# Three scalings of each resolvent step from VectorE to ScalarE, steps at every second unit, and the kernel's largest entry without GpSimd

### Which function is being tuned?

```python
def _s4_kernel(Lambda, p, q, B, Ct, step, L):          # L = 1024, 64 states
    Omega = jnp.exp(-2j * jnp.pi * (jnp.arange(L) / L))
    g = 2.0 / step * ((1.0 - Omega) / (1.0 + Omega))
    c = 2.0 / (1.0 + Omega)
    denom = g[:, None] - Lambda[None, :]
    cauchy = lambda v: (v[None, :] / denom).sum(-1)
    k00, k01 = cauchy(Ct.conj() * B), cauchy(Ct.conj() * p)
    k10, k11 = cauchy(q.conj() * B), cauchy(q.conj() * p)
    at_roots = c * (k00 - k01 * (1.0 / (1.0 + k11)) * k10)
    return jnp.fft.ifft(at_roots, L).real
...
y = irfft(rfft(xn, n=2*L) * rfft(K, n=2*L), n=2*L)[..., :L] + D[0] * xn
...
g, u = xn @ Wg.T, xn @ Wu.T          # 2752 columns each, dequantized 4-bit weights
h = silu(g) * u
out = x + y + h @ Wd.T
```

### What was edited?

The first three operations of each resolvent step, products of a table and one number per partition, become `scale_angles` on ScalarE; the other seven stay on VectorE. The eight steps stand at units 6, 8, ..., 20 instead of 8 to 15, and what follows them moves to later units: roots 22, columns 24, rows 26, scale 29. `partition_all_reduce` on GpSimd is gone: VectorE takes the maximum and minimum of each of the eight rows, and one matmul on TensorE against a tile of ones spreads the result to all partitions. The loads of the table move with the steps.

```diff
...
         e = small("e", [P, 24, M8])
         kcol = small("kcol", [P, M8])
         zrow = small("zrow", [1, P])
-        kabs = small("kabs", [P, M8])
+        kend = small("kend", [M8, 2])
+        kdiag = small("kdiag", [M8, M8])
         kmx = small("kmx", [P, 1])
         ksc = small("ksc", [P, 3], i32)
         angle = small("angle", [P, 2, P])
...
         dve_order, pool_order, wzero_done, below_done = (sem(n) for n in ("dve_order", "pool_order", "wzero_done", "below_done"))
         step_done, cauchy_done, s4_read, dft_done, kzero_done, kt_done, krow_done = \
             (sem(n) for n in ("step_done", "cauchy_done", "s4_read", "dft_done", "kzero_done", "kt_done", "krow_done"))
-        resolvent_done, roots_done, kcol_done, kabs_done, kscale_done = \
-            (sem(n) for n in ("resolvent_done", "roots_done", "kcol_done", "kabs_done", "kscale_done"))
+        resolvent_done, roots_done, kcol_done, kscale_done, numer_done, scaled_done, kmax_done, kall_done = \
+            (sem(n) for n in ("resolvent_done", "roots_done", "kcol_done", "kscale_done", "numer_done", "scaled_done", "kmax_done",
+                                 "kall_done"))
         kpad_out, kshift_in, flip_in, flip_done, strip_hi, strip_done = \
             (sem(n) for n in ("kpad_out", "kshift_in", "flip_in", "flip_done", "strip_hi", "strip_done"))
         wd_in = [sem(f"wd_in{j}") for j in range(7)]
...
                 sp.dma_start(xc_d[p, blk, :, kh, :, :, :].rearrange("p a k s -> p (a k s)"),
                              xo[p][:, j, :, :, :].rearrange("p a k s -> p (a k s)")).then_inc(xc_out, 16)
 
-            def load_angle(n):
-
-                m = n - 8
+            def load_angle(m):
                 if m > 0:
                     sp.wait_ge(resolvent_done, m)
                 sp.dma_start(angle[:, :, :], angle_d[m:m + 1].broadcast_to((P, 2, P))).then_inc(angle_in, 16)
...
                 store_h(0, 1, j)
             for g in range(1, NG):
 
-                if g == 3:
-                    load_angle(12)
                 if g > 1:
                     for j in (S1, S2, S4):
                         store_h(g - 1, 0, j)
...
                     store_w(g - 2, T4)
                 load_gate(2 * g + 2)
 
-                if 2 <= g <= 3:
-                    load_angle(4 * g + 1)
                 store_h(g - 1, 1, S1)
+                if g <= 4:
+                    load_angle(2 * g - 2)
                 store_h(g - 1, 1, S2)
                 if g > 1:
                     store_w(g - 2, T3)
...
                 store_w(g - 1, B11)
                 store_h(g, 0, S3)
 
-                if 2 <= g <= 3:
-                    load_angle(4 * g + 2)
                 store_h(g, 1, A11)
                 load_down(g - 1, 1)
                 store_w(g - 1, B21)
                 load_gate(2 * g + 3)
                 store_h(g, 1, S3)
 
-                if 2 <= g <= 3:
-                    load_angle(4 * g + 3)
+                if g <= 4:
+                    load_angle(2 * g - 1)
                 store_h(g, 0, A12)
                 store_h(g, 0, A22)
                 if g < NG - 1:
...
                     load_tail(0, 0)
                 store_w(g - 1, B22)
                 if g == 1:
-                    load_angle(8)
                     sp.wait_ge(kzero_done, 1)
                     for n in range(2):
                         sp.dma_start(kpad[n:n + 1, 0:P], zrow[0:1, :]).then_inc(kpad_out, 16)
-                if g == 6:
+                if g == 7:
                     sp.wait_ge(krow_done, 1)
                     sp.dma_start(kpad[:, P:].rearrange("n (b a) -> b n a", b=M8), krow[:, :, :]).then_inc(kpad_out, 16)
 
...
                 w_low(2 * g + 2, T4)
                 c22(n + 3)
                 d_low(g - 1, B22)
-                if g == 5:
-                    pool.wait_ge(kcol_done, 1)
-                    pool.partition_all_reduce(kabs[:, :], kcol[:, :], P, bass.bass_isa.ReduceOp.absmax)\
-                        .then_inc(kabs_done, 1)
 
 
             for j in (S1, S2, S4):
...
                 if n >= 1:
                     act.wait_ge(hf_done, 2 * full_before(n) + 2)
                 act.activation(u3[:, :], px[n % 2][:, :], ACT.Copy).then_inc(snap_done, 1)
+
+            def scale_angles(n):
+
+                if n % 2 or not 6 <= n < 6 + 2 * M8:
+                    return
+                m = (n - 6) // 2
+                act.wait_ge(angle_in, 16 * (m + 1))
+                if m == 0:
+                    act.wait_ge(numer_done, 1)
+                else:
+                    act.wait_ge(resolvent_done, m)
+                if m >= 2:
+                    act.wait_ge(cauchy_done, m - 1)
+                re, im, res = s4w[:, 0, :], s4w[:, 1, :], s4w[:, 2 + m % 2, :]
+                co, si = angle[:, 0, :], angle[:, 1, :]
+                act.activation(re, co, ACT.Copy, scale=sc[:, 3:4])
+                act.activation(im, si, ACT.Copy, scale=sc[:, 2:3])
+                act.activation(res, co, ACT.Copy, scale=sc[:, 5:6]).then_inc(scaled_done, 1)
 
             def silu_first(n):
                 act.wait_ge(prod_done, products_before(n) + TURN_POS[1] + 1)
...
                     d_high(g - 2, T1)
                 w_high(2 * g + 1, B11)
                 snap_s5(n)
+                scale_angles(n)
                 h_high(g - 1, 1, A22)
                 w_high(2 * g + 1, B21)
                 snap_u2(n)
...
                 up_nibble(2 * g + 2)
                 w_high(2 * g + 2, B11)
                 snap_s5(n + 2)
+                scale_angles(n + 2)
                 w_high(2 * g + 2, B21)
                 d_high(g - 1, B21)
                 snap_u2(n + 2)
...
 
             def s4_steps(n):
 
-                if 9 <= n < 9 + M8:
-                    m = n - 9
+                if n % 2 and 7 <= n < 7 + 2 * M8:
+                    m = (n - 7) // 2
                     pe.wait_ge(resolvent_done, m + 1)
                     pe.matmul(pv[0][:, 8 * m:8 * m + 8], s4w[:, 2 + m % 2, :], vw[:, :], start=True, stop=True)\
                         .then_inc(cauchy_done, 1)
-                if n == 18:
+                if n == 23:
                     pe.wait_ge(roots_done, 1)
                     pe.wait_ge(tab_in, 48)
                     pe.matmul(pv[1][:, 0:2 * M8], dft[:, 0, :], e[:, 1:3, :], start=True, stop=False)
                     pe.matmul(pv[1][:, 0:2 * M8], dft[:, 1, :], e[:, 0:2, :], start=False, stop=True)\
                         .then_inc(dft_done, 1)
-                if n == 20:
+                if n == 25:
                     pe.wait_ge(kcol_done, 1)
                     pe.transpose(pv[0][0:M8, 0:P], kcol[:, :], ident[:, :]).then_inc(kt_done, 1)
+                if n == 28:
+
+                    pe.wait_ge(kmax_done, 1)
+                    pe.matmul(pv[1][:, 0:M8], angle[0:M8, 0, :], kdiag[:, :], start=True, stop=True).then_inc(kall_done, 1)
 
             for q in range(4):
                 for j in range(7):
...
                 dve.tensor_scalar(sc[0:NS, 5:6], par[0:NS, 0, 0:1], -1.0, None, ALU.mult)
                 dve.tensor_copy(sc[NS:P, 5:6], par[NS:P, 0, 1:2])
                 dve.memset(sc[0:NS, 6:7], 0.0)
-                link(dve.tensor_scalar(sc[NS:P, 6:7], sc[NS:P, 2:3], -1.0, None, ALU.mult))
+                dve.tensor_scalar(sc[NS:P, 6:7], sc[NS:P, 2:3], -1.0, None, ALU.mult).then_inc(numer_done, 1)
 
             def resolvent(m):
-                dve.wait_ge(angle_in, 16 * (m + 1))
-                if m >= 2:
-                    dve.wait_ge(cauchy_done, m - 1)
+                dve.wait_ge(numer_done, 1)
+                dve.wait_ge(scaled_done, m + 1)
                 re, im, res = s4w[:, 0, :], s4w[:, 1, :], s4w[:, 2 + m % 2, :]
                 co, si = angle[:, 0, :], angle[:, 1, :]
-                dve.tensor_scalar(re, co, sc[:, 3:4], None, ALU.mult)
-                dve.tensor_scalar(im, si, sc[:, 2:3], None, ALU.mult)
-                link(dve.tensor_scalar(res, co, sc[:, 5:6], None, ALU.mult))
                 dve.scalar_tensor_tensor(out=im, in0=co, scalar=sc[:, 4:5], in1=im, op0=ALU.mult, op1=ALU.add)
                 link(dve.scalar_tensor_tensor(out=res, in0=si, scalar=sc[:, 6:7], in1=res, op0=ALU.mult, op1=ALU.add))
                 dve.tensor_tensor(re, re, re, ALU.mult)
...
 
             def kernel_rows():
                 dve.wait_ge(kt_done, 1)
-                dve.tensor_copy(krow[:, :, :], pv[0][0:M8, 0:P].rearrange("b (a n) -> b n a", n=2)).then_inc(krow_done, 1)
+                rows = pv[0][0:M8, 0:P]
+                dve.tensor_copy(krow[:, :, :], rows.rearrange("b (a n) -> b n a", n=2)).then_inc(krow_done, 1)
+                dve.memset(angle[0:M8, 0, :], 1.0)
+                dve.tensor_reduce(kend[:, 0:1], rows, AX.X, ALU.max)
+                link(dve.tensor_reduce(kend[:, 1:2], rows, AX.X, ALU.min))
+                link(dve.scalar_tensor_tensor(out=kend[:, 0:1], in0=kend[:, 1:2], scalar=-1.0, in1=kend[:, 0:1],
```

(19 more changed lines are left out.)

### Where does the old version spend its time?

How to read it: one execution, slowest core, us unless ns; L and a number is a source line. 1 busy time by engine, 2 the same in 40 slices (tenths; PEclk the granted TensorE clock), 3 DMA queues, 4 the chain that set the end, 5 groups by cost and what they waited for, 6 DMA issues and landing times. The chain is left out here.

```text
span 1493.5 us, 17048 instructions
## 1 busy us (share of the span) xinstructions
PE 1333.8 (89%) x6299; PEld 630.9 (42%) x6299; DVE 957.6 (64%) x1057; ACT 457.3 (31%) x801; POOL 674.7 (45%) x484
## 2 busy tenths in 40 slices
PE   1557899988998999989999999449999999999998
PEld 1423444433443444434444444124444444444444
DVE  4744478899999898678898988535233332432341
ACT  3533444434444354444444543221000000000000
POOL 3642466766678688687978786341000000000000
PEclk9978999999999999999999999769999999999999
DMA  5301554343433344344444443779756236335431
GB/s 177 86 29 70 225 166 131 125 133 115 132 124 117 131 134 140 124 139 134 142 134 141 139 137 112 233 247 365 248 185 222 92 109 221 92 110 196 126 101 57
DMA packets 164646, 218.09 MB, mean 146 GB/s; under 512 B 41426, under 2 KB 121940, under 8 KB 162644
## 3 DMA queue, kind: packets, MB, share of 16 engines
q1 hardware_dynamic: 163988, 209.86, 42.8%
q10 hardware_dynamic: 576, 7.14, 1.4%
HBM read 139.64 MB, written 77.34 MB: 145 GB/s over the span
## 5 line engine op out<-in xcount | busy, mean ns | idle before, releaser
L1310 PE MATMUL px<-xo,wo 128*128 128x512 f16 x2016 | 473.9, 389 | 59.1 <-ACT py L960 30.2
L1310 PEld LDWEIGHTS px<-xo,wo 128*128 128x128 f16 x2016 | 200.1, 100 | 308.7 <-issue 26.5
L684 POOL TENSOR_TENSOR wo<-wf,wo 128x512 f16<-128x512 f32 x147 | 236.5, 1619 | 71.9 <-ACT wo L918 71.9
L703 POOL TENSOR_TENSOR hs<-hf,hs 128x512 f16<-128x512 f32 x154 | 210.8, 1375 | 103.2 <-ACT hs L953 96.1
L1394 PE MATMUL px<-wd,hr 128*128 128x512 f16 x1056 | 235.0, 382 | 10.7 <-DMA wd<-w_d 10.7
L1310 PE MATMUL pz<-xo,wo 128*128 128x512 f16 x1008 | 233.6, 382 | 0.0
L1394 PEld LDWEIGHTS px<-wd,hr 128*128 128x128 f16 x1056 | 102.6, 98 | 131.1 <-DMA wd<-w_d 11.2
L1310 PEld LDWEIGHTS pz<-xo,wo 128*128 128x128 f16 x1008 | 99.5, 99 | 120.8 <-issue 4.6
L1925 DVE SCALAR_TENSOR_TENSOR acc<-px,acc 128x512 f32<-128x512 f32 x32 | 22.1, 691 | 155.3 <-PE px L1394 151.3
L953 ACT ACTIVATE hs<-hf 128x512 f16<-128x512 f32 x154 | 94.5, 621 | 80.8 <-DVE hf L1569 48.2
L693 POOL TENSOR_TENSOR ds<-wf,ds 128x512 f16<-128x512 f32 x69 | 104.2, 1511 | 33.1 <-ACT ds_more L939 20.1
(11 more groups left out here) (211 smaller groups left out, 1406.5 us busy)
## 6 DMA issues: line engine op xcount, KB each, us to landing
h_d<-hs SPq DMA_DIRECT2D x154, 256.0 KB, 3.7
hr<-h_d SPq DMA_DIRECT2D x56, 704.0 KB, 4.2
w_d<-ds SPq DMA_DIRECT2D x69, 256.0 KB, 3.9
wd<-w_d SPq DMA_DIRECT2D x4, 2816.0 KB, 12.5
sz<-in_sz_gate SPq DMA_DIRECT2D x21, 512.0 KB
sz<-in_sz_up SPq DMA_DIRECT2D x21, 512.0 KB
sz<-in_sz_down SPq DMA_DIRECT2D x20, 512.0 KB
xc_d<-xo SPq DMA_DIRECT2D x8, 1024.0 KB, 10.5
```

The lines of the kernel that those rows point to most:

```text
L684: pool.tensor_tensor(w_dest(t, j, 1), w_place_of(j), w_dest(t, j, 0), ALU.subtract).then_inc(wlo_done, 1)
L703: pool.tensor_tensor(hs[:, j, :, 1, :], h_place_of(p, j), hs[:, j, :, 0, :], ALU.subtract)\
L1310: done = pe.matmul(bank[:, :], wo[t % 2][:, j, wp, k * P:(k + 1) * P], xo[p][:, j, xp, k, :], start=(j in (0, 3) and k == 0 and wp == 0 an ...
```

### How fast was the old version?

| what | before |
|---|---|
| median of 3 runs | 1498.66 us |
| profiled execution: its own time / span in the trace | 1495.27 us / 1493.5 us |
| TensorE matmuls busy | 1333.8 us (89%) |
| VectorE busy | 957.6 us (64%) |
| GpSimd busy | 674.7 us (45%) |
| ScalarE busy | 457.3 us (31%) |
| granted TensorE clock, mean | 0.966 |

### What was predicted before the run?

VectorE's list was taken to set the pace from 280 to 520 us, with all gains on TensorE's path: 23.5 + 5 (clock) + 4 - 7 - 4, about 22 us, so 1498.7 - 22 = 1477 us, between 1467 and 1489.

### Did it help?

Change in run time: -1.2%.

The changed kernel takes 1481.33 us (median of 4 runs, 1480.14 to 1481.95) against 1499.05 us for the kernel before, measured beside it (4 runs). The ratio is 0.9875, with a 95% interval of 0.9859 to 0.9892: 1.25% faster. The profiled execution of the kernel before, 1495.27 us, is shorter than each of its four timed ones, so the two traces differ by 14.3 us and not by the whole 17.7.

What follows compares the result with a forecast made beforehand.

Steps and rivals of the forecast that it cites:

- What bounds the stretch: From 280 to 520 us VectorE, busy 232.4 of 240 us, sets the pace, not TensorE, which idles 23.5 us.
- Room on ScalarE: ScalarE, busy 102 of 240 us, takes its three passes early in a unit, well before VectorE's step.
- The feared slowing through the new dependence: ScalarE's passes, up to 15 us, delay PSUM copies and eight units still overrun: about 1510 us; chance of slower 0.03.
- About 4 us for what stays of a step: Resolvent steps on VectorE: three operations go, 24.1 us in all; the rest takes about 4 us a step.
- Some 7 us of idle left over: TensorE, over the 15 units with the spread steps: some 7 us of idle stays, VectorE averaging 16.3 us a unit.
- 5 us back from the clock: From 280 to 520 us the granted clock of 0.97 costs some 5 us, counted as gain.
- 4 us for the all-reduce: Removing GpSimd's all-reduce returns about 4 us of the 7.4 that TensorE idles from 520 to 700 us.
- 3 to 5 us for the roots at unit 22: The burst of small operations for the roots stays and may cost 3 to 5 us at unit 22.

### Why was the prediction right, and which of its steps missed?

**The cause.** The kernel became 17.7 us faster (1499.05 to 1481.33 us) because VectorE, whose list set the pace while the eight resolvent steps ran, no longer falls so far behind TensorE. Both halves of the change do this, in about equal parts, and neither does alone what both do. With the three scalings moved to ScalarE and nothing else changed, the kernel took 1487.9 us (ratio 0.9924, interval 0.9895 to 0.9952). With the wider spacing (a step in every second unit, the roots later, and the all-reduce away from GpSimd) but the scalings still on VectorE, it took 1489.47 us (0.9935, 0.9913 to 0.9956). The intervals of both lie above that of the whole change (0.9859 to 0.9892). The two gains, 12.0 and 10.5 us, add up to 22.5 us, more than the whole, which the uncertainty allows. TensorE's idle time where the steps ran (280 to 520 us) fell from 23.5 to 9.8 us.

**What bounds the stretch: right.** The forecast read from the busy shares that VectorE sets the pace there and that every microsecond of TensorE's idle time is on the path. Over the same piece of work, 667.65 us long before and 652.33 after, TensorE's idle time fell by 16.0 us and the time by 15.3.

**Room on ScalarE: right.** It was forecast that ScalarE takes the three passes early in a unit without holding anyone up. They took 0.39 us each, 9.4 us in all, and ended before VectorE reached the step: VectorE went from the operation in front straight into each of the eight steps (0.0 us of idle time), in unit 8 at 293.09 us. The feared slowing through the new dependence, to 1510 us, did not come.

**About 4 us for what stays of a step: missed.** This is the term that was mis-sized. The forecast subtracted the three operations and left the other seven at 4.1 us a step. They measured 6.7 us: VectorE's time in the steps went from 56.7 us for ten operations (the sum of their groups) to 53.3 us for seven. Subtracting 24.1 us was therefore wrong. Of the 48 operations with two inputs, 34 now began while a GpSimd operation ran and took 1.12 to 1.40 us; the other 14 took 0.28 to 0.34 us. Before, the three scalings in front had met GpSimd's work (19 of 24), and only 11 of the 48 did. The Trainium skill, "SBUF — State Buffer", section "Who interferes with whom", says that a VectorE instruction with two SBUF inputs contends with a GpSimd instruction that reads SBUF, and one with a single input outside the two-port modes does not. The trace agrees: the reciprocal, with one input, took 0.95 us in each of the eight steps after, five times beside a GpSimd operation and three times not. The scalings (`tensor_scalar`, one tensor input) did lengthen beside GpSimd, from 0.27 to 1.2 us; whether they ran in a two-port mode, no trace shows.

**Some 7 us of idle left over: missed.** This followed from an average. With 16.3 of 18 us a unit, VectorE seemed no fuller than in the later units, where TensorE idles 4.8 us in 180. It measured 9.8 us from 280 to 520 us and 2.7 us more in the 40 us behind, for two reasons. The first is the term above: 14.3 us plus half of 6.7 us is 17.7 us a unit and not 16.3. The second is where the steps landed. The steps' result was late only in units 8, 12, 16 and 20. There VectorE's list holds, ahead of the step, two dequantizations and four sums (6.3 us in unit 8, 280.75 to 287.01 us), where units 6, 10, 14 and 18 have two dequantizations and only one of these sums (0.7 us in unit 10). In unit 8 it worked without a wait from 274.6 to 309.5 us, TensorE waited 2.73 us for it at 300 us, and then VectorE itself waited 3.36 us for TensorE, since what it spares in a later unit comes too late for this one:

```profile
300.36 0.39 PE L1346 MATMUL pv<-vw,s4w 128*128 128x8 f32 x2 [2.73 <-DVE s4w L1680]
```

```profile
312.85 0.69 DVE L1572 TENSOR_TENSOR u<-pz,u 128x512 f32<-128x512 f32 x1 [3.36 <-PE pz L1321]
```

That wait alone is not the cause: with the small matmul that reads a step's result moved one unit later the kernel took 1482.54 us, no less, and the waits moved to ScalarE's copies. With six of the seven operations of each step left out it took 1469.48 us, so what stays of the steps on VectorE costs 10.9 us by the ratios to the kernel before and 11.9 by the medians. With the steps moved to the odd units it took 1475.83 us, 3.9 us less than the changed kernel by the ratios and 5.5 by the medians. The intervals overlap there, so a third to a half of the cost may hang on where the steps stand, which isn't proven. How that would divide between the lighter list and the other neighbours on GpSimd stays open.

**5 us back from the clock: missed, nothing came back.** Over the same piece of work TensorE was busy 631.9 us before and 632.6 us after. The mean granted clock from 280 to 520 us went only from 0.97 to 0.98, because the four waits that stayed each brought a stretch of low clock. It is 1.00 in the stretches of 40 us without one of the waits of 2.73 us and 0.96 in the others. The 12 matmuls behind the wait at 300 us took 4.44 us instead of 2.75:

```profile
320.00:360.00 40.00, 39.88 (x187) 18.13 (x186) 38.43 (x34) 19.89 (x38) 29.56 (x19) 1.00 0.40 130
360.00:400.00 40.00, 36.87 (x164) 16.24 (x163) 35.11 (x33) 17.81 (x35) 27.72 (x21) 0.96 0.44 139
```

```profile
300.61 4.44 PE L1321 MATMUL px<-xo,wo 128*128 128x512 f16 x12
304.88 2.75 PE L1321 MATMUL py<-xo,wo 128*128 128x512 f16 x12
```

**4 us for the all-reduce: about right, not proven.** With it put back on GpSimd the kernel took 1484.39 us, 3.1 us more, within the measurement's uncertainty. What it adds to the 10.5 us of the wider spacing was not measured apart.

**3 to 5 us for the roots at unit 22: too much.** In the 40 us around them (560 to 600 us) TensorE idles 1.4 us.

The sum came out at 22 us of gain, and 17.7 were measured, 1481.33 us against the 1477 forecast. That it came so near is in part luck. With their measured sizes its terms give 23.5 + 0 (clock) + 3.1 - 12.5 - 1.4 = 12.7 us: two terms were too good by about 5 us each, and the roots, charged with more than they cost, made up for a part. The rest of the gain is in no term of the forecast, and where it comes from stays open; the median before (1499.05 us) also lies 3.8 us above the execution whose trace gave the 23.5 us.

### What carries over to other kernels?

When work is taken off an engine whose operations lengthen beside a busy neighbour, don't subtract its busy time. Count how many operations of the step begin beside the neighbour's before and after, for those that stay may take over the waiting: here 30 began so and were lengthened before and 34 after, and 24 us of operations removed gave 8 to 12 us. Where engines meet at every unit, compare the engine's list unit by unit with the unit's length, because an average of 90% hides a unit that overruns. A wait for one late result can be only the first of several that stand behind the same late engine, so removing it may gain nothing.

### What did the runs show of the hardware that was not expected?

VectorE's operations with two inputs on 128x128 f32 tiles took 0.28 to 0.35 us alone and 1.1 to 1.4 us beside GpSimd's `tensor_tensor`, about the length of the neighbour's operation and not of their own; a `tensor_scalar` of the same size took 0.27 us at its shortest and 1.2 us at its median in the kernel before. ScalarE did the same scaling in 0.39 us, each of 24 times. GpSimd's all-reduce, with 0.6 us of work, stood in a gap of 13.6 us on that engine in the kernel before (its last operation ended at 598.2, the next began at 611.81 us), and yet the kernel without it is only 3.1 us faster by the medians. Its neighbours on GpSimd's timeline:

```profile
597.09 1.16 POOL L693 TENSOR_TENSOR ds<-wf,ds 128x512 f16<-128x512 f32 x1
...
611.81 3.38 POOL L703 TENSOR_TENSOR hs<-hf,hs 128x512 f16<-128x512 f32 x3 [7.00 <-issue]
```
